# VectorE weights a group's rows ahead of adding the products of the group before it; layer 3 with a ring of 16 groups of gathered rows and four product banks

## The chip, the cores and the metric

The kernel runs on one core of a Trainium2 chip. The time is that of the whole kernel on the device, in microseconds (us); a profiled execution also gives a span, from its first to its last recorded instruction. PE is TensorE, PEld its weight load, DVE VectorE, ACT ScalarE, POOL GpSimd, SP the engine that issues most plain transfers.

## What is computed

Four graph layers on 3125 nodes with 256 features, 53,125 edges sorted by their target node, float32. Each layer normalises the nodes, applies ReLU and adds its result to `x`. Layers 2 and 3 are attention over the edges that enter a node, with eight heads; the change is in what these two share (first layer 2, then layer 3):

```python
scores = jnp.einsum('ehd,ehd->eh', Q[dst], K[src]) * SCALE
...
w = jnp.exp(scores - attn_max[dst])
attn_sum = jnp.zeros((n, H), w.dtype).at[dst].add(w)
w = w / (attn_sum[dst] + 1e-08)
msg = V[src] * w[:, :, None]
out = jnp.zeros((n, H, D), msg.dtype).at[dst].add(msg)
...
e = jax.nn.leaky_relu(s1[:, src] + s2[:, dst], ALPHA)
...
attn = ex / denom[:, dst]
msg = attn[:, :, None] * Wh[:, src]
out = jax.vmap(lambda m: jax.ops.segment_sum(m, dst, num_segments=N))(msg)
```

## The kernel before

The edges stand in 464 tiles of 128 edge slots (`ET`); a tile's edges all enter one block of 128 nodes. `attend` runs layer 2 (names with `t2`) and layer 3 (`t3`). Four tiles are a group (`GA`), 116 groups in all (`GROUPS`); four groups, 16 tiles, are a chunk, and a softmax is taken once for each of the 29 chunks. Every engine runs its own `work(it, k)` for step after step, k counting groups; `NA` = 8 steps are one pass of its loop. A step works on different groups at once:

- POOL gathers group k+1: four indirect transfers, one for each tile, from the table of the layer (L1231) into slot k+1 of `rows`, a ring of eight groups. Before it issues them it waits until the group eight back has been multiplied (`summed`, L1228).
- PE expands the target nodes' queries for group k+1 (L1244: one-hot matrix by three bf16 parts), and multiplies group k-6 (`LAG` = 6): two pairs of tiles, each pair two products into one of three PSUM banks `pM` (L1271). A product waits for the weighted rows (`weighted`), for the one-hot matrix `oh`, and for a free bank (`added`).
- VectorE scores group k (L1427 to L1434), adds the two pairs of products of group k-6 to the running sums `acc` (L1450), and weights the gathered rows of group k-5 in place (L1459, "weighting" below). The weights come as `pcols`.
- ScalarE makes the one-hot matrices: `oht` for group k+1 (L1300, L1304), `oh` for group k-4 (L1340, L1344).

The softmax of a chunk lies across two steps, called c4 = 0 and c4 = 1 (c4 is k % 4). In step 0 PE turns the scores (L1255), ScalarE copies them out as `lev` (L1319), VectorE bends them (layer 3, L1397), sweeps them twice (L1401, L1404), and, behind its sums, runs a serial chain of small operations on one partition (`chain`, L1364 to L1389, "the chain"). In step 1 PE turns its result `into` (L1261), ScalarE copies it as `enter` (L1323), VectorE raises the maxima (L1408 to L1415), ScalarE takes the exponential `prob` (L1328), PE multiplies group k-6 (in its queue ahead of the rest), spreads the factor (L1284 to L1286) and turns `prob` (L1288), and ScalarE copies that into `pcols` (L1331). VectorE can then weight the first group of that chunk, and scales the running sums by the factor (L1442) ahead of that group's sums. Each engine takes its instructions strictly in order.

Of the kernel before, what the change touches and what calls it, by code (L numbers as in the profile page):

```python
# [17 lines left out]
I32 = mybir.dt.int32  # L18
# [6 lines left out]
H = 8  # L25
# [14 lines left out]
NA = 2 * LONG // GA  # L40
GROUPS = ET // GA
BODY = GROUPS // NA
# [35 lines left out]
def build(nc, x, src, dst, edge_type_8, edge_weight, L0_gnn_weight, L1_gnn_weight, L2_gnn_Wq, L2_gnn_Wk,  # L78
# [18 lines left out]
    with top:  # L97
# [30 lines left out]
        src_idx = sb(top, "src_idx", [P, ET + 2 * LONG], I32)  # L128
# [164 lines left out]
        def constants_and_edges(w0, s_w0, s_zero):  # L293

            with ExitStack() as c:
# [118 lines left out]
                with nc.Block() as block:  # L414
# [76 lines left out]
                    def _(dve):  # L491
# [67 lines left out]
                        go(v.memset(src_idx[:, ET:ET + 2 * LONG], 0))  # L559
# [562 lines left out]
        def attend(tag, table_of, front, parts, whole_of=None, floor=None, scale=1.0, slope=None):  # L1122
# [5 lines left out]
            dots = front == D  # L1128
            wide = front + MW
            least = -3e38 if floor is None else floor  # L1130
            with ExitStack() as c:
# [3 lines left out]
                rows = sb(c, tag + "rows", [P, NA, GA, wide])  # L1135
                prod = sb(c, tag + "prod", [P, GA, D]) if dots else None
                idx = sb(c, tag + "idx", [P, NA, GA], I32)
# [19 lines left out]
                gathered = [sem(c, f"{tag}gathered{k}") for k in range(NA)]  # L1157
# [16 lines left out]
                def exists(it, k):  # L1174

                    return not isinstance(it, int) or 0 <= it * NA + k < GROUPS

                def tiles(it, k, i=0, n=GA):
                    return bass.ds(it * (NA * GA) + (k * GA + i), n)

                def bank(k, pair):

                    n = (k % NA) * 2 + pair
                    return 1 if n == 2 * NA - 1 else n % 3

                def free_after(k, pair):

                    n = (k % NA) * 2 + pair
                    return {1: 1, 2: 1, 2 * NA - 1: 1}.get(n, 2)
# [4 lines left out]
                def steps(eng, work):  # L1194

                    for k in range(NA):
                        work(0, k - 1)
                    with eng.Fori(1, BODY) as it:
                        for k in range(NA):
                            work(it, k - 1)  # L1200
                    for k in range(GROUPS % NA + LAG + 1):
                        work(BODY + k // NA, k % NA - 1)

                with nc.Block() as block:
                    @block.sync
                    def _(sp):
                        def load(it, k):
                            k += 1
                            if exists(it, k):
                                need(sp, oht_made, NA, it, k - 3)  # L1210
                                sp.dma_start(bl[:, k % 4, :], ldst_seq[bass.ds(it * (NA * GA * P) + k * (GA * P), GA * P)]
                                             .partition_broadcast(NP)).then_inc(bl_in[k % 4], 16)
                                if k % 4 == 0:
                                    s = k // 4
                                    need(sp, gap_made, 2, it, s - 1)
                                    for h in range(H):
                                        sp.dma_start(marks[h * LONG:(h + 1) * LONG, s, :],
                                                     planes[bass.ds(it * (2 * LONG) + s * LONG, LONG), :]
                                                     ).then_inc(marks_in[s], 16)
# [3 lines left out]
                    def _(pool):  # L1223
                        def gather(it, k):
                            k += 1
                            if exists(it, k):
                                pool.wait_ge(idx_made, it * NA + (k + 1))
                                need(pool, summed, NA * GA, it, (k - NA + 1) * GA)  # L1228
# [8 lines left out]
                    def _(pe):  # L1237
                        def expand(it, k):
                            own = owners(pe, own_d, it, k, NT, GA, NA * GA)
                            pe.wait_ge(oht_made, it * NA + (k + 1))  # L1240
                            need(pe, multiplied, NA, it, k - 1)
# [6 lines left out]
                        def work(it, k):  # L1248
# [3 lines left out]
                            if c4 == 0 and softmax_of_last:  # L1252
                                pe.wait_ge(known, it * NA + k)
                                need(pe, rescaled, 2, it, s)
                                nc.tensor.transpose(pB[:, 0:P], sc[:, at, :, :].rearrange("p h t -> p (h t)"), ident[:, :]  # L1255
                                                    ).then_inc(scores_turned, 1)
                            if c4 == 1 and softmax_of_last:
                                pe.wait_ge(into_made, it * 2 + (s + 1))
# [5 lines left out]
                            if exists(it, k - LAG):  # L1264
                                g = (k - LAG) % NA
                                pe.wait_ge(weighted, it * NA + (k - LAG + 1))
                                pe.wait_ge(oh_made, it * NA + (k - LAG + 1))
                                for i in range(GA):
                                    if i % 2 == 0:
                                        need(pe, added, NA * 2, it, (k - LAG) * 2 + i // 2 - free_after(g, i // 2))  # L1270
                                    nc.tensor.matmul(product(g, i // 2), oh[:, g % 4, i, :], rows[:, g, i, front:wide],  # L1271
                                                     start=i % 2 == 0, stop=i % 2 == 1).then_inc(summed, 1)
                            if c4 == 0 and softmax_of_last:
                                pe.wait_ge(ends_made, it * 2 + (s + 1))
# [4 lines left out]
                            if c4 == 1 and softmax_of_last:  # L1279
                                pe.wait_ge(factor_made, it * 2 + (s + 1))  # L1280
                                pe.wait_ge(oh_made, it * NA + (k - 4))
# [5 lines left out]
                                pe.wait_ge(prob_made, it * 2 + (s + 1))  # L1287
# [8 lines left out]
                    def _(act):  # L1296
                        def compare(it, k):
                            act.wait_ge(bl_in[k % 4], it * 32 + (16 * (k // 4) + 16))
                            need(act, oht_made, NA, it, k)
                            nc.scalar.activation(away[:, :], bl[:, k % 4, :], ACT.Abs, scale=-1.0, bias=iota_p[:, :]  # L1300
                                                 ).then_inc(away_made, 1)
                            act.wait_ge(away_made, it * NA + (k + 1))
                            need(act, expanded, NA, it, k - 1)
# [3 lines left out]
                        def work(it, k):  # L1307
# [4 lines left out]
                            if c4 == 0 and exists(it, k - 4):  # L1312
                                need(act, into_made, 2, it, s)
                                for to, of in ((cut_a[:, :, 1:LONG + 1], broken), (cut_b[:, :, 0:LONG], closed)):
                                    nc.scalar.activation(to, of[:, bass.ds(it * (2 * LONG) + s * LONG, LONG)]
                                                         .unsqueeze(1).to_broadcast([1, H, LONG]), ACT.Copy).then_inc(cuts_made, 1)
                                act.wait_ge(scores_turned, it * 2 + (s + 1))
                                need(act, gap_made, 2, it, s)
# [376 lines left out]
```

## Time and profile before

| | us |
|---|---|
| median of 3 runs | 3866.91 |
| lowest, highest | 3865.75, 3870.93 |
| profiled execution: time | 3874.74 |
| profiled execution: span | 3872.9 |

Layer 2's loop gathers from 1944 to 2706 us of the span, layer 3's from 3053 to 3803. Times of the trace count from the start of the span. "Idle before" a row is idle time of that engine just ahead of that instruction, with what ended it; "issue" is none that the profile shows. "x8" on a line of the trace counts instructions that follow each other; a product in float32 is two of them, on PE and PEld each. PEclk is the TensorE clock that was granted, 1.0 for 2.4 GHz and 0.5 for 1.2 GHz, as a mean.

### The profile page before, as it was taken

The page shows a single profiled execution, that of the slowest core. Times are in us where ns is not written, and L with a number is a line of the kernel's source. Part 1 is how long each engine was busy: PE and PEld are TensorE (multiplying, and loading weights), DVE is VectorE, ACT ScalarE, POOL GpSimd, SP SyncE. Part 2 cuts the span into 40 slices and gives each one's busy share as a digit, 9 for nine tenths or more (in the row PEclk, how much of TensorE's full clock was granted, in tenths as well). Part 3 has the DMA queues.
Part 4 walks back from the last instruction along what each step waited for, and adds up shares of the span by engine and source line. Part 5 has one row for each costly group of instructions (what it writes and reads, how often), then busy time and mean ns, then how long its engine had stood idle before and what let it go on. Part 6 is the DMA issues. An engine that isn't in the chain of part 4 may idle for free. (4 is left out here: it accounts for less than half of the span.)

```text
span 3872.9 us, 53878 instructions
## 1 busy us (share of the span) xinstructions
PE 2408.4 (62%) x9836; PEld 1689.1 (44%) x9837; DVE 2055.6 (53%) x4663; ACT 1338.6 (35%) x3167; POOL 2195.6 (57%) x1878
## 2 busy tenths in 40 slices
PE   1666666666438555555756777777564566666664
PEld 0444444444213333433445555555453444544553
DVE  5444444444253334333668888788635355555555
ACT  0322222222112000000345545455364555555552
POOL 1288888888701777776066666565000366666661
PEclk9966676666668777776879878778787776666665
DMA  6277777777665333334176666666000344444443
GB/s 209 57 104 102 102 103 101 103 101 103 80 205 229 104 104 104 104 104 89 74 205 194 188 184 188 183 186 172 22 0 6 111 116 109 112 113 110 113 111 60
DMA packets 268686, 461.54 MB, mean 119 GB/s; under 512 B 50660, under 2 KB 186990, under 8 KB 265311
## 3 DMA queue, kind: packets, MB, share of 16 engines
q0 software_dynamic: 149504, 310.86, 37.7%
q1 hardware_dynamic: 117534, 148.89, 12.5%
q10 hardware_dynamic: 1600, 1.28, 0.1%
q8 instruction: 14, 0.23, 0.0%
q14 instruction: 34, 0.27, 0.0%
HBM read 343.48 MB, written 117.38 MB: 119 GB/s over the span
## 5 line engine op out<-in xcount | busy, mean ns | idle before, releaser
L1020 POOL DMA_INDIRECT partial<-msg,idx x464 | 751.0, 1618 | 239.2 <-ACT msg L1002 111.3
L1231 POOL DMA_INDIRECT t3rows<-wh_table,t3idx x464 | 496.8, 1071 | 498.1 <-DVE t3idx L1462 245.1
L1231 POOL DMA_INDIRECT t2rows<-kv_table,t2idx x464 | 480.3, 1035 | 372.6 <-issue 168.9
L1073 POOL DMA_INDIRECT g1msg<-rel_table,g1idx x464 | 441.9, 952 | 324.5 <-DVE g1idx L1110 183.3
L1086 PE MATMUL g1pM<-g1msg,g1oh 128*128 128x256 f32 x928 | 339.8, 530 | 265.8 <-DMA g1msg<-rel_table,g1idx 228.6
L1271 PE MATMUL t3pM<-t3rows,t3oh 128*128 128x264 f32 x928 | 389.0, 590 | 153.3 <-DVE t3rows L1459 153.3
L983 PE MATMUL pE<-table,join 128*128 x928 | 397.5, 595 | 108.4 <-ACT join L996 105.0
L1086 PEld LDWEIGHTS g1pM<-g1msg,g1oh 128*128 128x128 f32 x928 | 233.1, 263 | 372.6 <-issue 199.1
L1271 PE MATMUL t2pM<-t2rows,t2oh 128*128 128x264 f32 x928 | 298.8, 476 | 111.1 <-DVE t2rows L1459 111.1
L1271 PEld LDWEIGHTS t3pM<-t3rows,t3oh 128*128 128x128 f32 x928 | 257.8, 291 | 227.4 <-issue 130.0
L983 PEld LDWEIGHTS pE<-table,join 128*128 128x128 f32 x928 | 226.0, 285 | 236.3 <-issue 215.9
L976 PE MATMUL pJ<-same,ohw 128*128 128x128 f32 x928 | 188.1, 365 | 187.5 <-DVE ohw L949 187.1
L1099 DVE TENSOR_TENSOR acc<-acc,g1pM 128x256 f32 x232 | 97.7, 421 | 364.4 <-PE g1pM L1086 346.9
L1002 ACT ACTIVATE msg<-pE 128x256 f32<-128x256 f32 x464 | 178.2, 384 | 304.8 <-PE pE L983 295.6
L1271 PEld LDWEIGHTS t2pM<-t2rows,t2oh 128*128 128x128 f32 x928 | 207.2, 235 | 167.6 <-issue 108.5
L976 PEld LDWEIGHTS pJ<-same,ohw 128*128 128x128 f32 x928 | 160.2, 260 | 258.4 <-DVE ohw L949 256.2
L636 ACT ACTIVATE rstd<-rstd 128x26 f32<-128x26 f32 x5 | 1.1, 226 | 758.8 <-DVE rstd L173 758.8
L960 DVE TENSOR_TENSOR idx<-where,spare 128x4 int32<-128x4 f32 x116 | 18.9, 163 | 443.1 <-DMA partial<-msg,idx 442.9
L1450 DVE TENSOR_TENSOR acc<-acc,t3pM 128x264 f32 x232 | 99.6, 429 | 277.7 <-PE t3pM L1271 265.7
L996 ACT ACTIVATE join<-pJ 128x512 f32<-128x512 f32 x116 | 69.3, 597 | 329.0 <-PE pJ L976 329.0
L1427 DVE TENSOR_TENSOR t2prod<-t2rows,t2pE 128x1024 f32<-128x1024 f32 x116 | 140.9, 1215 | 60.5 <-DMA t2rows<-kv_table,t2idx 40.3
L1459 DVE TENSOR_TENSOR t3rows<-t3rows,t3pcols 128x1056 f32<-128x1056 f32 x116 | 145.0, 1250 | 38.5 <-ACT t3pcols L1331 24.0
(355 smaller groups left out, 4807.3 us busy)
## 6 DMA issues: line engine op xcount, KB each, us to landing
bs<-src_seq SPq DMA_DIRECT2D x116, 256.0 KB
rel_table<-ry SPq DMA_DIRECT2D x26, 1024.0 KB
t2bl<-ldst_seq SPq DMA_DIRECT2D x116, 128.0 KB, 3.5
t3bl<-ldst_seq SPq DMA_DIRECT2D x116, 128.0 KB, 3.2
partial<-acc SPq DMA_DIRECT2D x4, 3328.0 KB
part<-partial SPq DMA_DIRECT2D x4, 3200.0 KB
partial<-msg,idx POOLq DMA_INDIRECT x464
g1msg<-rel_table,g1idx POOLq DMA_INDIRECT x464
```

What stands on the lines that cost most here:

```text
L976: ins = nc.tensor.matmul(pJ[q % 2][:, i * P:(i + 1) * P], ohw[:, q % 2, i, :], same[:, q % 2, i, :], start=True, stop=True)
L983: nc.tensor.matmul(pE[n % 2][:, 0:D], join[:, q % 2, i * P:(i + 1) * P], table[:, bass.ds(own[i], 1), :], start=True, stop=True).then_inc( ...
L1002: nc.scalar.activation(msg[:, q % R0, i, :], pE[n % 2][:, 0:D], ACT.Copy).then_inc(messaged, 1)
L1020: nc.gpsimd.indirect_dma_start(partial, bass.IndirectOffsetOnAxis(ap=idx[:, q % R0, i:i + 1], axis=0), msg[:, q % R0, i, :], None, compute ...
L1073: nc.gpsimd.indirect_dma_start(msg[:, q, i, :], None, rel_table, bass.IndirectOffsetOnAxis(ap=idx[:, q, i:i + 1], axis=0)).then_inc(filled ...
L1086: nc.tensor.matmul(product(q, i // 2), oh[:, q * G + i, :], msg[:, q, i, :], start=i % 2 == 0, stop=i % 2 == 1).then_inc(summed, 1)
L1099: v.tensor_tensor(at, at, product(q, pair).unsqueeze(1), ALU.add).then_inc(added, 1)
L1231: nc.gpsimd.indirect_dma_start(rows[:, k, i, :], None, table_of, bass.IndirectOffsetOnAxis(ap=idx[:, k, i:i + 1], axis=0)).then_inc(gather ...
L1271: nc.tensor.matmul(product(g, i // 2), oh[:, g % 4, i, :], rows[:, g, i, front:wide], start=i % 2 == 0, stop=i % 2 == 1).then_inc(summed, 1)
L1427: v.tensor_tensor(prod[:, :, :], rows[:, slot, :, 0:front], e, ALU.mult).then_inc(multiplied, 1)
L1450: v.tensor_tensor(a, a, product(k - LAG, pair).unsqueeze(1), ALU.add).then_inc(added, 1)
L1459: v.tensor_tensor(m, m, pc.unsqueeze(3).to_broadcast([P, GA, H, HB]), ALU.mult).then_inc(weighted, 1)
```

## The change

VectorE's step is put into another order. The adding becomes `add_up`, the weighting `weigh`, their bodies unchanged. In three of four steps `weigh` now stands ahead of `add_up`, and in the step with the chain thus ahead of the chain too; in step c4 = 1, where the weights of a new chunk are due only then, it stays at the end. This holds for both layers. Layer 3 alone gets `ring=16`, so that `NA`, the loop length and all counts by it become 16 (layer 2 keeps 8), and `banks=4` for the products; the expansion's PSUM tile shrinks there to make room for the bank. The padding of `src_idx` grows with the ring. The same counters with `ring` and `chunks` for `NA` and 2 are left out below.

```diff
-        def attend(tag, table_of, front, parts, whole_of=None, floor=None, scale=1.0, slope=None):
+        def attend(tag, table_of, front, parts, whole_of=None, ring=2 * LONG // GA, banks=3, floor=None, scale=1.0, slope=None):
...
+            chunks = ring // 4
+            body = GROUPS // ring
...
-                rows = sb(c, tag + "rows", [P, NA, GA, wide])
+                rows = sb(c, tag + "rows", [P, ring, GA, wide])
...
-                pE = [ps(c, f"{tag}pE{s}", [P, 2 * 512]) for s in range(2)]
-                pM = [ps(c, f"{tag}pM{s}", [P, 512]) for s in range(3)]
+                pE = [ps(c, f"{tag}pE{s}", [P, max(512, GA * front)]) for s in range(2)]
+                pM = [ps(c, f"{tag}pM{s}", [P, 512]) for s in range(banks)]
...
-                    n = (k % NA) * 2 + pair
-                    return {1: 1, 2: 1, 2 * NA - 1: 1}.get(n, 2)
+                    n = (k % ring) * 2 + pair
+                    return {1: 1, 2: 1, 2 * ring - 1: 1}.get(n, 2) if banks == 3 else banks - 1
...
-                                need(pool, summed, NA * GA, it, (k - NA + 1) * GA)
+                                need(pool, summed, ring * GA, it, (k - ring + 1) * GA)
...
-                            if exists(it, k - LAG):
-                                own = owners(dve, own_d, it, k - LAG, NT, GA, NA * GA)
...
-                                    v.tensor_tensor(a, a, product(k - LAG, pair).unsqueeze(1), ALU.add).then_inc(added, 1)
+                            if c4 != 1:
+                                weigh(it, k)
+                            add_up(it, k)
                             if c4 == 0 and exists(it, k - 4):
-                                dve.wait_ge(ends_turned, it * 2 + (s + 1))
+                                dve.wait_ge(ends_turned, it * chunks + (s + 1))
                                 chain(it, s)
-                            if exists(it, k - LAG + 1):
-                                g = (k - LAG + 1) % NA
...
+                            if c4 == 1:
+                                weigh(it, k)
...
-            attend("t3", wh_table, H, s2_parts, whole_of=s2, slope=0.2)
+            attend("t3", wh_table, H, s2_parts, whole_of=s2, ring=16, banks=4, slope=0.2)
```

What this moves on VectorE is shown at three places of layer 3 (`t3pM0` to `t3pM3` are the banks, `t3pE` the expansion, `t3sc` the scores; L1459 of before is L1415 now, L1450 is L1407). First a step c4 = 3, in the code behind the loop. Before, it scored, added two products, weighted, and went on to the bend of the next step:

```order
L1433 TENSOR_TENSOR t3sc<-t3rows,t3pE1 128x4x8
L1434 COPY t3idx<-src_idx 128x4
L897 TENSOR_LOAD own_d
L1450 ISA
L1450 TENSOR_TENSOR acc<-acc,t3pM2 128x264
L1450 ISA
L1450 TENSOR_TENSOR acc<-acc,t3pM0 128x264
L1459 TENSOR_TENSOR t3rows<-t3rows,t3pcols 128x4x264
L1397 SCALAR_TENSOR_TENSOR t3lev<-t3lev 128x128
```

The same step of the changed kernel:

```order
L1459 TENSOR_TENSOR t3sc<-t3rows,t3pE1 128x4x8
L1460 COPY t3idx<-src_idx 128x4
L1415 TENSOR_TENSOR t3rows<-t3rows,t3pcols 128x4x264
L895 TENSOR_LOAD own_d
L1407 ISA
L1407 TENSOR_TENSOR acc<-acc,t3pM2 128x264
L1407 ISA
L1407 TENSOR_TENSOR acc<-acc,t3pM3 128x264
L1423 SCALAR_TENSOR_TENSOR t3lev<-t3lev 128x128
```

The weighting (`t3rows<-t3rows,t3pcols`) has moved past both sums. Second, VectorE in step c4 = 0 of the loop, ahead of the chain. Before:

```order
L1434 COPY t3idx<-src_idx 128x4
L897 ISA
L897 TENSOR_LOAD own_d
L1447 REGISTER_ALU
L1172 REGISTER_ALU
L1450 ISA
L1450 TENSOR_TENSOR acc<-acc,t3pM0 128x264
```

and now:

```order
L1460 COPY t3idx<-src_idx 128x4
L1415 TENSOR_TENSOR t3rows<-t3rows,t3pcols 128x4x264
L895 ISA
L895 TENSOR_LOAD own_d
L1404 REGISTER_ALU
L1172 REGISTER_ALU
L1407 ISA
L1407 TENSOR_TENSOR acc<-acc,t3pM0 128x264
```

Here too the weighting has come ahead of the sums, and so ahead of the chain that follows them. Third, VectorE from the end of that chain into step c4 = 1. Before:

```order
L1387 TENSOR_SCALAR t3drop<-t3drop 1x8
L1362 REGISTER_ALU
L1389 TENSOR_SCALAR t3ahead<-t3ahead_of 1x8
L1459 TENSOR_TENSOR t3rows<-t3rows,t3pcols 128x4x264
L1408 SCALAR_TENSOR_TENSOR t3fwd<-t3marks,t3enter,t3top_of 128x128
```

and now:

```order
L1387 TENSOR_SCALAR t3drop<-t3drop 1x8
L1362 REGISTER_ALU
L1389 TENSOR_SCALAR t3ahead<-t3ahead_of 1x8
L1434 SCALAR_TENSOR_TENSOR t3fwd<-t3marks,t3enter,t3top_of 128x128
L1436 REGISTER_ALU
```

Between the chain and the raise that needs `enter` no weighting is left.

## Rows read from the trace of the kernel before

**Rows 1.** The page's first part: busy time, share of the span, instructions.

```profile
PE 2408.4 (62%) x9836; PEld 1689.1 (44%) x9837; DVE 2055.6 (53%) x4663; ACT 1338.6 (35%) x3167; POOL 2195.6 (57%) x1878
```

**Rows 2.** Layer 2, layer 3: PE, PEld, DVE, ACT, POOL busy, PEclk, DMA, GB/s.

```profile
1980.00:2728.00 748.00, 531.07 (x2553) 398.13 (x2553) 609.31 (x1115) 402.14 (x975) 452.79 (x435) 0.82 0.65 181
...
3087.00:3826.00 739.00, 493.14 (x2543) 369.53 (x2543) 384.60 (x1032) 399.32 (x974) 471.11 (x437) 0.65 0.43 109
```

**Rows 3.** Groups by line from 2900 us on: busy, mean ns, idle before and releasers.

```profile
L1231 POOL DMA_INDIRECT t3rows<-wh_table,t3idx x464 | 496.8, 1071 | 498.1 <-DVE t3idx L1462 245.1 <-issue 156.8 <-PE t3pM L1271 94.7
...
L1271 PE MATMUL t3pM<-t3rows,t3oh 128*128 128x264 f32 x928 | 389.0, 590 | 153.3 <-DVE t3rows L1459 153.3
...
L1450 DVE TENSOR_TENSOR acc<-acc,t3pM 128x264 f32 x232 | 99.6, 429 | 277.7 <-PE t3pM L1271 265.7 <-issue 9.6 <-DVE acc L1450 0.4
...
L1433 DVE TENSOR_TENSOR t3sc<-t3rows,t3pE 128x32 f32<-128x32 f32 x116 | 23.4, 202 | 54.9 <-DMA t3rows<-wh_table,t3idx 54.7
```

**Rows 4.** The tiles t3pcols and t2pcols: duration min/median/max, first to last start.

```profile
L1331 ACT ACTIVATE t3pcols<-t3pB x29: 277/278/278, 3086.7 to 3826.0; 128x128 f32<-128x128 f32 x29
...
L1331 ACT ACTIVATE t2pcols<-t2pB x29: 277/278/278, 1980.4 to 2727.9; 128x128 f32<-128x128 f32 x29
```

**Rows 5.** ScalarE in layer 3, in order of time: start, duration, operation, [idle before].

```profile
3400.99 0.28 ACT L1331 ACTIVATE t3pcols<-t3pB 128x128 f32<-128x128 f32 x1 [3.47 <-PE t3pB L1288]
...
3411.51 0.25 ACT L1319 ACTIVATE t3lev<-t3pB 128x128 f32<-128x128 f32 x1
...
3426.74 0.28 ACT L1331 ACTIVATE t3pcols<-t3pB 128x128 f32<-128x128 f32 x1 [4.59 <-PE t3pB L1288]
...
3438.82 0.28 ACT L1319 ACTIVATE t3lev<-t3pB 128x128 f32<-128x128 f32 x1 [1.46 <-PE t3pB L1255]
...
3454.41 0.28 ACT L1331 ACTIVATE t3pcols<-t3pB 128x128 f32<-128x128 f32 x1 [4.51 <-PE t3pB L1288]
```

**Rows 6.** VectorE in the same chunk of layer 3, in order of time.

```profile
3438.75 1.25 DVE L1459 TENSOR_TENSOR t3rows<-t3rows,t3pcols 128x1056 f32<-128x1056 f32 x1
...
3439.92 0.28 DVE L1397 SCALAR_TENSOR_TENSOR t3lev<-t3lev 128x128 f32<-128x128 f32 x1
...
3442.48 0.43 DVE L1450 TENSOR_TENSOR acc<-acc,t3pM 128x264 f32 x1 [1.12 <-PE t3pM L1271]
...
3444.25 0.43 DVE L1450 TENSOR_TENSOR acc<-acc,t3pM 128x264 f32 x1 [1.34 <-PE t3pM L1271]
...
3447.26 0.16 DVE L1389 TENSOR_SCALAR t3ahead<-t3ahead_of 1x8 f32<-1x8 f32 x1
```

**Rows 7.** PE's products in layer 3 (x8 is four products), in order of time.

```profile
3412.20 2.04 PE L1271 MATMUL t3pM<-t3rows,t3oh 128*128 128x264 f32 x8 [1.31 <-DVE t3rows L1459]
...
3428.44 3.88 PE L1271 MATMUL t3pM<-t3rows,t3oh 128*128 128x264 f32 x8 [1.51 <-DVE t3rows L1459]
...
3434.28 3.88 PE L1271 MATMUL t3pM<-t3rows,t3oh 128*128 128x264 f32 x8 [1.66 <-DVE t3rows L1459]
...
3438.33 0.45 PE L1255 MATMUL t3pB<-ident,t3sc 128*128 128x128 f32 x1
...
3440.13 3.88 PE L1271 MATMUL t3pM<-t3rows,t3oh 128*128 128x264 f32 x8 [1.35 <-DVE t3rows L1459]
...
3448.72 3.88 PE L1271 MATMUL t3pM<-t3rows,t3oh 128*128 128x264 f32 x8 [0.81 <-DVE t3rows L1459]
```

**Rows 8.** POOL's gathers in layer 3, in order of time.

```profile
3437.79 0.95 POOL L1231 DMA_INDIRECT t3rows<-wh_table,t3idx  x1 [0.30 <-issue]
...
3439.04 1.78 POOL L1231 DMA_INDIRECT t3rows<-wh_table,t3idx  x1 [0.30 <-issue]
```

**Rows 9.** VectorE and PE in a chunk of layer 2, in order of time.

```profile
2338.18 1.22 DVE L1427 TENSOR_TENSOR t2prod<-t2rows,t2pE 128x1024 f32<-128x1024 f32 x1 [0.79 <-DMA t2rows<-kv_table,t2idx]
...
2345.51 3.88 PE L1271 MATMUL t2pM<-t2rows,t2oh 128*128 128x264 f32 x8 [0.89 <-DVE t2rows L1459]
```

**Rows 10.** VectorE at the start of the block behind layer 3.

```profile
3846.53 0.35 DVE L1479 TENSOR_SCALAR acc<-acc 128x208 f32<-128x208 f32 x1 [1.37 <-PEq L118]
```

More of the change, by code:

```diff
@@ L1194, in steps @@
                 def steps(eng, work):
-                    for k in range(NA):
+                    for k in range(ring):
                         work(0, k - 1)
-                    with eng.Fori(1, BODY) as it:
-                        for k in range(NA):
+                    with eng.Fori(1, body) as it:
+                        for k in range(ring):
                             work(it, k - 1)
-                    for k in range(GROUPS % NA + LAG + 1):
-                        work(BODY + k // NA, k % NA - 1)
+                    for k in range(GROUPS % ring + LAG + 1):
+                        work(body + k // ring, k % ring - 1)
                 with nc.Block() as block:
@@ L1252, in work @@
                             if c4 == 0 and softmax_of_last:
-                                pe.wait_ge(known, it * NA + k)
-                                need(pe, rescaled, 2, it, s)
+                                pe.wait_ge(known, it * ring + k)
+                                need(pe, rescaled, chunks, it, s)
                                 nc.tensor.transpose(pB[:, 0:P], sc[:, at, :, :].rearrange("p h t -> p (h t)"), ident[:, :]
@@ L1330, in work @@
-                                need(act, weighted, NA, it, k - 9)
+                                act.wait_ge(probs_turned, it * chunks + (s + 1))
+                                need(act, weighted, ring, it, k - 9)
                                 nc.scalar.activation(pcols[:, at, :, :].rearrange("p h t -> p (h t)"), pB[:, 3 * P:4 * P],
@@ L1373, in chain @@
                                                     ALU.add, ALU.max))
-                            need(dve, into_turned, 2, it, s)
+                            need(dve, into_turned, chunks, it, s)
                             for j, of in ((0, ahead_of[:, :, 0:LONG]), (1, behind_of[:, :, 1:LONG + 1])):
-                                ins = v.tensor_tensor(into[:, j, :, :], of, starts[:, bass.ds(it * (2 * LONG) + (s * LONG + j), LONG)]
+                                ins = v.tensor_tensor(into[:, j, :, :], of, starts[:, bass.ds(it * (chunks * LONG) + (s * LONG + j), LONG)]
                                                       .unsqueeze(1).to_broadcast([1, H, LONG]), ALU.add)
@@ L1389, in chain, with add_up, weigh @@
                             v.tensor_scalar(ahead[:, :, 0], ahead_of[:, :, LONG], least, None, ALU.max).then_inc(into_made, 1)
+                        def add_up(it, k):
+                            if exists(it, k - LAG):
+                                own = owners(dve, own_d, it, k - LAG, NT, GA, ring * GA)
+                                if (k - LAG) % 4 == 0:
+                                    r = (k - LAG) // 4
+                                    dve.wait_ge(factors_spread, it * chunks + (r + 1))
+                                    need(dve, added, ring * 2, it, (k - LAG) * 2)
+                                    a = acc[:, bass.ds(own[0], 1), :].rearrange("p t (h d) -> p (t h) d", h=H)
+                                    v.tensor_tensor(a, a, pB[:, 2 * P:2 * P + H].unsqueeze(2).to_broadcast([NP, H, HB]),
+                                                    ALU.mult).then_inc(rescaled, 1)
+                                    dve.wait_ge(rescaled, it * chunks + (r + 1))
+                                for pair in range(2):
+                                    n = (k - LAG) * 2 + pair
+                                    dve.wait_ge(summed, it * (ring * GA) + (2 * n + 2))
+                                    need(dve, added, ring * 2, it, n)
+                                    a = acc[:, bass.ds(own[2 * pair], 1), :]
+                                    v.tensor_tensor(a, a, product(k - LAG, pair).unsqueeze(1), ALU.add).then_inc(added, 1)
+                        def weigh(it, k):
+                            if exists(it, k - LAG + 1):
+                                g = (k - LAG + 1) % ring
+                                dve.wait_ge(pcols_made, it * chunks + ((k - LAG + 1) // 4 + 1))
+                                m = rows[:, g, :, front:wide].rearrange("p g (h d) -> p g h d", h=H)
+                                pc = pcols[:, g // 4 % 2, :, (g % 4) * GA:(g % 4 + 1) * GA].rearrange("p h t -> p t h")
+                                v.tensor_tensor(m, m, pc.unsqueeze(3).to_broadcast([P, GA, H, HB]), ALU.mult).then_inc(weighted, 1)
                         def work(it, k):
@@ L1461, in _ @@
-                        for k in range(NA):
+                            if c4 == 1:
+                                weigh(it, k)
+                        for k in range(ring):
                             v.tensor_copy(idx[:, k, :], src_idx[:, k * GA:(k + 1) * GA]).then_inc(idx_made, 1)
```

148 lines of the change are left out of this document (64 added, 84 removed).

## The prediction

> **What bounds the kernel now.** I read the page first, then the busy time of the two edge loops, then single chunks of them in order of time. On the page no engine is full: PE is busy 62% of the span, POOL 57%, VectorE 53% [rows 1]. The change touches only the two loops of `attend`, layer 2 and layer 3, so the rest of the span (here some 2200 us) stays.
>
> In the windows of the two loops each engine again has idle time: in layer 2 VectorE is busy 609 of 748 us, in layer 3 no engine reaches 500 of 739 us, and PE's granted clock is 0.65 there against 0.82 in layer 2 [rows 2]. The groups of layer 3 show who waits: VectorE 277.7 us ahead of the sums (265.7 for PE's products), PE 153.3 us for the weighting, POOL 94.7 us for products that free a slot of the ring [rows 3]. These are three sides of one ring: weighting, product, sum, next weighting.
>
> The beat of both loops is the chunk of four groups, one softmax each. ScalarE's `pcols` (L1331) ends a softmax 29 times per layer; its first and last start give (2727.9-1980.4)/28 = 26.70 us per chunk in layer 2 and (3826.0-3086.7)/28 = 26.40 us in layer 3 [rows 4]. A chunk has three legs, and I follow the one that starts at 3426.74 in layer 3:
>
> Leg 1, `pcols` to `lev` (L1319). ScalarE has three rounds of one-hot work in its queue ahead of `lev`. Where PE is quick they alone set the leg: 3400.99 to 3411.51 = 10.52 us, with no idle time noted ahead of `lev`. Where PE runs cold `lev` comes 12.08 us after `pcols`, 1.46 us of it waiting for PE [rows 5]. PE is late because its product starts only when VectorE has weighted, and VectorE weights only after the sums of the product before: products begin at 3428.44 and 3434.28, 5.84 us apart, of which 3.88 are product and 1.66 a wait for the weighting [rows 7].
>
> Leg 2, `lev` to the end of VectorE's serial chain (L1389): 3438.82 to 3447.42 = 8.60 us. The sums of this step wait 1.12 and 1.34 us in it, and the bend of the scores starts only when the weighting at 3438.75 is through [rows 5, 6].
>
> Leg 3, chain end to the next `pcols`: 3447.42 to 3454.41 = 6.99 us [rows 5, 6]. VectorE weights before anything else, so PE waits 0.81 us for it and starts the last product at 3448.72, 1.30 us after the chain [rows 7]; factor and probabilities queue behind that product.
>
> **The change, part by part.** No arithmetic is added or removed. Three edits:
>
> 1. *Weighting ahead of the sums* (both layers, three steps of four). PE then finds its next product ready. In leg 1 of layer 3 PE runs product, expansion, product without a gap: from the row at 3434.28 to the turning of the scores at 3438.33 is 4.05 us for one product with its expansion at the low clock [rows 7]. From the first product, 1.70 us after `pcols`, two of these end at 9.8 us and the turn of the scores (0.45) at 10.25: inside ScalarE's 10.52. So leg 1 becomes 10.53 us in every chunk, cold or not. What limits it next is ScalarE.
>
> Leg 2 is now VectorE's own work: `lev` itself, 0.28 [rows 5], and a hop, say 0.33 us; from the bend to where the sums are due 3442.48-1.12-3439.92 = 1.44 us; the weighting, moved ahead of the chain, 1.25; from the first sum through the chain 0.46 + (3447.42-3444.25) = 3.63 us [rows 6]. Together 6.65 us. At the low clock the product that these sums need starts at 10.25 and its second half is added 4.12 us later in the row (3444.25 against 3440.13), 14.4 us after `pcols`, which makes the leg some 7.0 [rows 6, 7]. I take 6.85, the middle, as the clock differs from chunk to chunk.
>
> Leg 3 loses the weighting between chain and product: without that wait of 0.81 us PE starts about 0.5 us after the chain instead of 1.30 [rows 7]. 6.99-0.81 = 6.18 us. VectorE itself now idles some 0.7 us there for `enter`, which was covered by the weighting; PE's product ends later than what follows on VectorE, so that is free.
>
> Sum for layer 3: 10.53+6.85+6.18 = 23.6 us a chunk against 26.40, 28 x 2.8 = 78 us. At the end of the layer four products stand without a new softmax between; three weightings of 1.25 us leave the path there, 4 us more.
>
> 2. *Ring of 16.* The gather of a group waited for the product eight groups back; now sixteen. In rows: POOL's 94.7 us of waiting for products and VectorE's 54.7 us for gathered rows [rows 3] have no cause left, except in the first chunk, where POOL starts from nothing. It is needed for the 23.6, not a gain beside it. POOL's own pace: one gather is 0.95 us and 0.30 to the next [rows 8], 16 x 1.25 = 20.0 us a chunk. But a gather that meets the weighting is stretched: the one at 3439.04 takes 1.78 us, from inside a weighting that ends at 3440.00 [rows 6, 8]. With POOL always at work each of the four weightings can catch one: by the mean of 1071 ns, 20.0 + 16 x 0.12 = 22.0 us; if all four catch at 0.83 us, 23.4. Both are under 23.6, by little. The Trainium skill ("SBUF — State Buffer", section "Who interferes with whom") says that a VectorE instruction with both inputs in SBUF contends with a GpSimd instruction that reads SBUF; the trace agrees with 1.78 us against 0.95. The same section infers that a `tensor_tensor` leaves descriptor generation alone; the measured 1.78 us decides against that here.
>
> 3. *Four product banks.* A product needs the sum of three pairs before it, not two; in the rows PE's waits are for the weighting, not for sums [rows 3], so I put it at nothing. Without it PE could stall on a sum by at most one, 0.43 us.
>
> *Layer 2* has the new order alone. VectorE is the bound there: it is busy 81% of that window [rows 2]. The weighting moves ahead of the chain: +1.25 us a chunk. Back come 0.89 us in leg 3, PE's wait ahead of the product at 2345.51 [rows 9], and part of the waits that the later arrival covers: up to 0.79 us for gathered rows at 2338.18 [rows 9]. The ring stays at eight, and the group waited for there is freed by the first product of the chunk, which does not move. I take half of the 0.79: 1.25-0.89-0.4, about 0 a chunk; bounds -0.43 and +0.36, 28 times -12 and +10 us. Its end gains three weightings as well, 4 us; I take -2 for the layer.
>
> A doubled loop body in layer 3: I found no idle time at the loop's back edge now. As bound I take the 1.37 us that VectorE stood idle at a jump into another block [rows 10], seven times, 10 us; forecast 0.
>
> Total: 78+4+2 = 84 us off the profiled execution's 3874.74 us, 3790.7. That execution lies 7.8 us above the median of the runs, 3866.91; so the forecast is 3866.91-84 = **3783 us**.
>
> **Rivals.**
> *POOL becomes the bound of layer 3.* For it: POOL's pace of 22.0 to 23.4 us is within 0.2 to 1.6 us of the chunk forecast. Against: its ring now lets it run ten steps ahead. By 0.87 us lost at each of 116 weightings, 464 x 1.25 + 101 = 681 us of gathers from 3053: last gather near 3734, not 3801.9, and the layer 68 us shorter: 3867-70 = 3797. Chance 0.12. The Trainium skill's rule on two SBUF inputs, cited above, is the one behind this case.
>
> *The product after the chain finds the full clock.* At 2.4 GHz a product is 2.04 us, at 1.2 GHz 3.88 [rows 7]; the one after the chain is the slow one in the chunks read in both layers [rows 7, 9]. If a denser PE kept the clock, each chunk of layer 2 would lose 1.8 us more, 52 us, and layer 3 would run into POOL at 22 to 23: 3783-52-15 = 3716. Against: with products done earlier PE idles longer ahead of the turn of `into`, not shorter. Chance 0.07.
>
> *Only half of layer 3 comes.* Leg 1 was 10.52 already in chunks with quick products, and leg 2 may stay bound by PE's cold product: then leg 3's 0.81 and some 0.7 a chunk remain, 28 x 1.5 = 42 us: 3825. Chance 0.15.
>
> *Slower: the weighting ahead of the chain is paid and nothing returns.* The chain then starts 1.2 us later in each of 57 chunks, +68 us: 3935. It decides if PE starts the last product no earlier than now after the chain and `lev` comes no earlier, that is if legs 1 and 3 together give less than 1.2 us. In layer 3 the waits of 1.12 and 1.34 us in leg 2 speak against it [rows 6]; in layer 2 little does. Chance 0.05; in layer 2 alone it costs 34 us of the gain, which the range takes in.
>
> *Nothing happens* (ScalarE's and POOL's pace hide all): 0.03.
>
> **How the numbers follow.** The forecast has 0.58; its own range is the sum of the bounds (layer 3 from 68, POOL's case, to 89, with leg 2 at 6.65; layer 2 from -16 to +10; jumps up to 10), 3762 to 3819. With the POOL case inside it and the half case, 8 in 10 lie in 3748 to 3828. This kernel's measurement tells about 0.2%, 8 us, from no change. Faster: all cases but the last two, less what unknown costs may take of the half case, 0.90; same 0.04; slower 0.06.
>
> **What would show it.** Right: `lev` 10.5 us after `pcols` in every chunk of layer 3; VectorE's wait for products well under 265.7 us and its wait for gathers only at the start of layer 3; the last product of a chunk about 0.5 us after the chain end; layer 3's chunk at 23 to 24 us, layer 2's at 26.4 to 27.2. POOL's gathers back to back, with more of them near 1.8 us. Wrong: a layer 2 chunk over 27.2 us; a layer 3 in which VectorE waits for gathered rows throughout; products after the chain at 2.04 us; idle time on an engine every sixteen steps.

## The result and the profile after

| | before | after |
|---|---|---|
| median, us | 3866.33 (4 runs) | 3775.18 (4 runs) |
| lowest to highest | 3860.78 to 3870.93 | 3760.90 to 3777.49 |
| profiled execution: time, span | 3874.74, 3872.9 | 3775.08, 3773.1 |

The ratio is 0.9759, 95% interval 0.9741 to 0.9778: 91 us less by the medians, 99.7 between the two profiled executions, of which the trace gives: the chunks of layer 3 -84.1, its end -7.0, the chunks of layer 2 -0.2, its end -6.1; the other 2.3 us lie elsewhere. The tiles that mark the chunks [rows 4] are now:

```profile
L1331 ACT ACTIVATE t3pcols<-t3pB x29: 277/277/278, 3078.0 to 3733.2; 128x128 f32<-128x128 f32 x29
...
L1331 ACT ACTIVATE t2pcols<-t2pB x29: 277/278/278, 1978.6 to 2726.0; 128x128 f32<-128x128 f32 x29
```

That is (3733.2-3078.0)/28 = 23.40 us a chunk in layer 3, and 26.69 in layer 2, as before. The windows of layer 2 and layer 3 [rows 2]:

```profile
1980.00:2726.00 746.00, 533.73 (x2546) 395.19 (x2544) 611.26 (x1114) 399.71 (x971) 461.39 (x434) 0.83 0.66 181
3078.00:3733.00 655.00, 477.41 (x2551) 355.59 (x2548) 379.07 (x1032) 397.62 (x974) 457.97 (x437) 0.72 0.50 124
```

In layer 3 every engine is busy about as long as before, in 84 us less; what went is waiting. The groups of layer 3 [rows 3] name it (L1407 are the sums, L1459 the scoring now):

```profile
L1231 POOL DMA_INDIRECT t3rows<-wh_table,t3idx x464 | 483.8, 1043 | 388.2 <-DVE t3idx L1471 244.8 <-issue 132.2 <-PE t3pM L1271 8.4
L1271 PE MATMUL t3pM<-t3rows,t3oh 128*128 128x264 f32 x928 | 348.7, 539 | 43.1 <-DVE t3rows L1415 42.8
...
L1407 DVE TENSOR_TENSOR acc<-acc,t3pM 128x264 f32 x232 | 99.2, 428 | 129.5 <-PE t3pM L1271 119.5 <-DVE acc L1407 2.3 <-DVE acc L1399 2.2
...
L1459 DVE TENSOR_TENSOR t3sc<-t3rows,t3pE 128x32 f32<-128x32 f32 x116 | 23.0, 198 | 43.3 <-DMA t3rows<-wh_table,t3idx 29.3 <-issue 14.0
```

VectorE's wait for products fell from 265.7 to 119.5 us, PE's for the weighting from 153.3 to 42.8, POOL's for a free slot from 94.7 to 8.4. A new entry stands in the last row: 14.0 us of "issue". Two chunks of layer 3 on ScalarE, in order of time, show where it belongs:

```profile
3193.51 0.28 ACT L1331 ACTIVATE t3pcols<-t3pB 128x128 f32<-128x128 f32 x1 [3.99 <-PE t3pB L1288]
...
3203.95 0.25 ACT L1319 ACTIVATE t3lev<-t3pB 128x128 f32<-128x128 f32 x1
...
3216.81 0.28 ACT L1331 ACTIVATE t3pcols<-t3pB 128x128 f32<-128x128 f32 x1 [3.98 <-PE t3pB L1288]
...
3225.23 0.72 ACT L1300 ACTIVATE t3away<-t3bl,iota_p 128x512 bf16<-128x512 bf16 x1 [2.93 <-issue]
...
3230.38 0.25 ACT L1319 ACTIVATE t3lev<-t3pB 128x128 f32<-128x128 f32 x1
```

The first chunk goes as forecast: `lev` 10.44 us after `pcols`, the next `pcols` 23.30 after the last. In the second, ScalarE stands still for 2.93 us with nothing to wait for, and leg 1 takes 13.57 us. VectorE in the same two chunks:

```profile
3204.24 0.29 DVE L1423 SCALAR_TENSOR_TENSOR t3lev<-t3lev 128x128 f32<-128x128 f32 x1 [2.11 <-ACT t3lev L1319]
...
3205.60 1.25 DVE L1415 TENSOR_TENSOR t3rows<-t3rows,t3pcols 128x1056 f32<-128x1056 f32 x1
3206.77 0.99 DVE L1407 TENSOR_TENSOR acc<-acc,t3pM 128x264 f32 x2
...
3210.53 0.16 DVE L1389 TENSOR_SCALAR t3ahead<-t3ahead_of 1x8 f32<-1x8 f32 x1 [0.26 <-DVE t3drop L1387]
...
3226.14 0.21 DVE L1459 TENSOR_TENSOR t3sc<-t3rows,t3pE 128x32 f32<-128x32 f32 x1 [3.08 <-issue]
```

Leg 2 is 3203.95 to 3210.69 = 6.74 us, its two sums back to back. VectorE has such an idle time too, 3.08 us. Such a pair stands in five chunks, 94 us apart: every four chunks, where the loop of 16 steps jumps back. PE in the first chunk starts its last product 0.42 us after the chain's end:

```profile
3202.04 0.30 PE L1255 MATMUL t3pB<-ident,t3sc 128*128 128x128 f32 x1
...
3211.11 3.88 PE L1271 MATMUL t3pM<-t3rows,t3oh 128*128 128x264 f32 x8
```

The legs as means over the 28 chunks, worked out from all starts of L1331 and L1319 and ends of L1389, for the two kernels and those of the experiments:

| us | layer 3: legs 1, 2, 3 | chunk | layer 2: legs 1, 2, 3 | chunk |
|---|---|---|---|---|
| before | 11.22, 8.43, 6.76 | 26.40 | 11.90, 8.14, 6.66 | 26.70 |
| after | 11.05, 6.58, 5.77 | 23.40 | 11.00, 9.92, 5.77 | 26.69 |
| new order alone | 10.52, 7.86, 5.68 | 24.05 | 11.10, 9.97, 5.83 | 26.90 |
| ring and banks alone | 11.39, 7.16, 6.84 | 25.39 | 11.58, 8.56, 6.81 | 26.94 |
| after, layer 3 straight | 10.39, 6.42, 5.77 | 22.57 | 11.04, 9.96, 5.80 | 26.80 |
| before, long body | 11.55, 7.81, 6.52 | 25.88 | 11.38, 8.55, 6.53 | 26.46 |
| new order, long body | 11.33, 7.66, 5.50 | 24.50 | 11.15, 9.92, 5.62 | 26.69 |
| weighting behind chain | 11.04, 6.21, 6.80 | 24.05 | 10.99, 8.93, 6.55 | 26.47 |
| the same, early loads | 10.97, 5.57, 6.67 | 23.21 | 11.44, 8.82, 6.62 | 26.88 |
| two ahead | 10.42, 5.88, 5.61 | 21.90 | 11.25, 9.93, 5.52 | 26.70 |

Each row is one execution. Layer 2 has the same code in the kernel before, with ring and banks alone and with the long body in the old order, and its chunk lies between 26.46 and 26.94 us there, so a difference of less than half a microsecond in that column shows nothing by itself. The profiled execution before, 3874.74 us, is slow for its kernel and that of the long body in the old order, 3852.61, is fast for its own: they lie 22 us apart, the medians 3 us.

### The profile page after: what moved, and what is told of

It is laid out like the page before. It is cut to its first block and busy times, and to the rows that moved or that the text cites. A ratio compares the mean times of both kernels' runs of the same rounds, so it can differ in the third digit from the quotient of the medians.

```text
span 3773.1 us, 53612 instructions
## 1 busy us (share of the span) xinstructions
PE 2393.7 (63%) x9836; PEld 1670.6 (44%) x9837; DVE 2052.6 (54%) x4671; ACT 1335.6 (35%) x3167; POOL 2192.1 (58%) x1878
## 5 line engine op out<-in xcount | busy, mean ns | idle before, releaser
L1231 POOL DMA_INDIRECT t3rows<-wh_table,t3idx x464 | 483.8, 1043 | 388.2 <-DVE t3idx L1471 244.8
L1231 POOL DMA_INDIRECT t2rows<-kv_table,t2idx x464 | 490.3, 1057 | 364.8 <-issue 171.6
L981 PE MATMUL pE<-table,join 128*128 x928 | 410.1, 613 | 107.2 <-ACT join L994 105.0
L1271 PE MATMUL t3pM<-t3rows,t3oh 128*128 128x264 f32 x928 | 348.7, 539 | 43.1 <-DVE t3rows L1415 42.8
L981 PEld LDWEIGHTS pE<-table,join 128*128 128x128 f32 x928 | 235.2, 296 | 238.7 <-issue 218.0
L974 PE MATMUL pJ<-same,ohw 128*128 128x128 f32 x928 | 180.3, 354 | 183.3 <-DVE ohw L947 182.0
L1271 PEld LDWEIGHTS t3pM<-t3rows,t3oh 128*128 128x128 f32 x928 | 235.7, 267 | 99.9 <-issue 37.6
L974 PEld LDWEIGHTS pJ<-same,ohw 128*128 128x128 f32 x928 | 152.5, 249 | 254.0 <-DVE ohw L947 250.7
L1407 DVE TENSOR_TENSOR acc<-acc,t3pM 128x264 f32 x232 | 99.2, 428 | 129.5 <-PE t3pM L1271 119.5
L1415 DVE TENSOR_TENSOR t3rows<-t3rows,t3pcols 128x1056 f32<-128x1056 f32 x116 | 145.3, 1254 | 35.8 <-ACT t3pcols L1331 23.2
```

The costliest lines, as they stand in the source:

```text
L974: ins = nc.tensor.matmul(pJ[q % 2][:, i * P:(i + 1) * P], ohw[:, q % 2, i, :], same[:, q % 2, i, :], start=True, stop=True)
L981: nc.tensor.matmul(pE[n % 2][:, 0:D], join[:, q % 2, i * P:(i + 1) * P], table[:, bass.ds(own[i], 1), :], start=True, stop=True).then_inc( ...
L1231: nc.gpsimd.indirect_dma_start(rows[:, k, i, :], None, table_of, bass.IndirectOffsetOnAxis(ap=idx[:, k, i:i + 1], axis=0)).then_inc(gather ...
L1407: v.tensor_tensor(a, a, product(k - LAG, pair).unsqueeze(1), ALU.add).then_inc(added, 1)
L1415: v.tensor_tensor(m, m, pc.unsqueeze(3).to_broadcast([P, GA, H, HB]), ALU.mult).then_inc(weighted, 1)
```

## The experiments

The theory after the result: the order shortens legs 2 and 3, the ring keeps gathered rows from being late in leg 2, and the longer loop body costs the idle time at its jump. The rivals: the gain is the ring's, or the idle time is something else. Ratios are to the kernel before, with 95% intervals.

**Order alone: ring and banks as before.**

```diff
-attend("t3", ..., ring=16, banks=4, slope=0.2)
+attend("t3", ..., slope=0.2)
```

> The new order of VectorE in both layers, layer 3 with the old ring of 8 and three banks. My theory (order shortens the legs of layer 3, the ring is needed so that rows are there in time): layer 2 as in the changed kernel, 26.7 us a chunk; layer 3 between, 24.8 to 25.6 us a chunk, VectorE waiting for gathered rows in most chunks; total 3820 to 3845 us. Rival 'the order does it all': 3775. Rival 'the ring does it all': 3866.

3797.11 us, 0.9831 (0.9804 to 0.9857): better than expected. The scoring's row in layer 3:

```profile
L1459 DVE TENSOR_TENSOR t3sc<-t3rows,t3pE 128x32 f32<-128x32 f32 x116 | 23.7, 205 | 106.8 <-DMA t3rows<-wh_table,t3idx 104.0 <-PE t3pE L1244 2.5
```

With a ring of 8 VectorE waits 104.0 us for gathered rows, and leg 2 is 7.86 us instead of 6.58. Most of the gain is the order's, 1.7% of the 2.4%; no "issue" entry is left in this row.

**Ring and banks alone: the old order.**

```diff
-if c4 != 1:
-    weigh(it, k)
 add_up(it, k)
...
-if c4 == 1:
-    weigh(it, k)
+weigh(it, k)
```

> The old order of VectorE, layer 3 with the ring of 16 and four banks. My theory: the legs stay as before (pcols to lev 10.5 or 12 us, lev to chain end 8.4, chain end to pcols 6 to 7), some 20 us of waits for gathered rows go, and the longer loop body costs some 17 us at its back edges: 3850 to 3872 us. Rival 'the ring does it all': 3775 to 3790.

3850.48 us, 0.9966 (0.9946 to 0.9985), the time as expected. The legs were not: they were to stay, but leg 2 of layer 3 is 7.16 us instead of 8.43, and the chunk 25.39 instead of 26.40. ScalarE's idle time is there in the old order too, five times:

```profile
3248.61 0.72 ACT L1300 ACTIVATE t3away<-t3bl,iota_p 128x512 bf16<-128x512 bf16 x1 [2.76 <-issue]
```

**Straight code: the changed kernel without a loop in layer 3.**

```diff
-with eng.Fori(1, body) as it:
+for it in range(1, body):
     for k in range(ring):
         work(it, k - 1)
```

> The changed kernel with layer 3 written out as straight code, no loop. My theory (ScalarE and VectorE stand idle some 3 us at each of six passes because the body of 16 steps is fetched anew at its back edge): the six chunks of 25.3 to 26.6 us in layer 3 fall to 22 to 23.3, 17 us in all, 3755 to 3762 us. Rival 'the stall has another cause (marks, gathers, clock)': 3775, with the long chunks still there.

3754.07 us, 0.9721 (0.9699 to 0.9743), a microsecond under the expected range. No "issue" idle time above 1.8 us is left on ScalarE or VectorE, and the chunk is 22.57 us: 0.83 a chunk, 23 us, came back (21 us by the medians, 15 by the two ratios). Besides the five jumps this removes a sixth long chunk, at the loop's end, where ScalarE waited 2.62 us for SP's transfer of `bl`.

**Long body in the old order: layer 3's 8 steps twice in a pass.**

```diff
-with eng.Fori(1, BODY) as it:
-    for k in range(NA):
-        work(it, k - 1)
+with eng.Fori(0, (BODY - 1) // 2) as two:
+    for half in range(2):
+        for k in range(NA):
+            work(two * 2 + (1 + half), k - 1)
```

> The kernel before, with layer 3's loop body of 8 steps written twice, so 16 steps a pass; order, ring and banks as before. My theory (length of the body): idle time of 2 to 3 us on ScalarE and VectorE appears at each of six back edges, 10 to 18 us slower, 3876 to 3885. Rival 'the ring causes the stall, not the body': 3866.

3860.24 us, 0.9997 (0.9982 to 1.0013): the price was expected and did not come, but the idle time did, five times 2.21 to 3.22 us. ScalarE (L1328 is `lev` here, L1340 `pcols`):

```profile
3189.44 0.72 ACT L1309 ACTIVATE t3away<-t3bl,iota_p 128x512 bf16<-128x512 bf16 x1 [2.69 <-issue]
...
3196.12 0.25 ACT L1328 ACTIVATE t3lev<-t3pB 128x128 f32<-128x128 f32 x1
...
3208.41 0.28 ACT L1340 ACTIVATE t3pcols<-t3pB 128x128 f32<-128x128 f32 x1 [3.69 <-PE t3pB L1297]
```

So the length of the body makes the idle time: ring, order and banks are those of before. From `lev` to `pcols` it is 12.29 us here against 15.23 and 15.59 in the two chunks of [rows 5]: PE catches up while the others stand. The stopped chunks still take 27.4 us as a mean, the other 23 only 25.55 (26.40 is the mean before). That the others got quicker is not shown: all 28 chunks together differ by 15 us, the two profiled executions by 22. How much of the idle time was paid in the old order stays open.

**Long body in the new order, ring 8.** The same edit to the kernel with the order alone.

> The kernel with the new order alone (ring 8, three banks in both layers, 3797 us), its 8-step body of layer 3 written twice in one pass of the loop, so that the pass is as long as the changed kernel's. In the order before, the same edit left 2.2 to 3.2 us of idle time at five jumps back on ScalarE and cost nothing, as leg 2 got 2 us shorter in those chunks. Theory: in the new order leg 1 hangs on ScalarE and leg 2 on VectorE's own work, so that nothing takes the stall in, and six or seven times 2.5 to 3 us are paid: 3810 to 3818. Rival: the waits for gathered rows in leg 2 that a ring of 8 leaves (104 us) take it in: 3794 to 3802.

3809.15 us, 0.9870 (0.9850 to 0.9890), 12 us above that kernel and just under the theory's range. Chunk 24.50 against 24.05, in five chunks 27.3 to 27.8 with 14.8 to 15.5 us of leg 1. The idle time is paid in the new order, in part: leg 2 of those chunks is 6.5 to 6.8 us instead of 7.6, probably because the gathers catch up meanwhile.

**Three banks.**

```diff
-return {1: 1, 2: 1, 2 * ring - 1: 1}.get(n, 2) if banks == 3 else banks - 1
+return ({1: 1, 2: 1, 2 * ring - 1: 1} if ring == 8 else {0: 1, 1: 1}).get(n, 2)
...
-attend("t3", ..., ring=16, banks=4, slope=0.2)
+attend("t3", ..., ring=16, slope=0.2)
```

> The changed kernel with three product banks in layer 3 instead of four (the ring stays at 16). The prediction put the fourth bank at nothing, since PE waited for weightings and not for sums. Theory: 3775 us within 5 us of the changed kernel, and layer 3's chunk at 23.4 us. Rival: with the sums now behind the weighting each sum comes up to 1.25 us later, PE then waits for a free bank, one to three times a chunk at up to 0.43 us: 12 to 36 us slower, 3787 to 3811, and PE's idle time ends on VectorE's sums.

3782.4 us, 0.9791 (0.9768 to 0.9814), whose interval overlaps that of the change; layer 3's chunk is 23.40 us in both. The bank is worth nothing that shows. The two profiled executions are 9.7 us apart, and all of it lies ahead of layer 3's first `pcols` (3087.8 against 3078.0), 6 us of it in the chunks of layer 2 (26.91), which the edit does not touch.

**The weighting behind the chain again, in that one step.**

```diff
-if c4 != 1:
+if c4 > 1:
     weigh(it, k)
...
-if c4 == 1:
+if c4 < 2:
     weigh(it, k)
```

> The changed kernel, except that in the step with the chain the weighting goes back behind the chain, in both layers; in the other two steps it stays ahead of the sums. Theory (the prediction's terms): leg 2 gets 1.25 us shorter and leg 3 about 0.8 to 0.9 us longer, in both layers, so a chunk changes by -0.4 us or, where the waits in layer 2 come back, by 0: 3752 to 3775 us, layer 3's leg 3 at 7.0 us. Rival: starting the product early after the chain is what the gain hangs on, as the delay shifts PE's whole leg 1 as well: 3795 us or more.

3789.17 us, 0.9805 (0.9781 to 0.9829): between theory and rival. Layer 2 behaved (leg 2 -0.99, leg 3 +0.78), but leg 2 of layer 3 got only 0.37 us shorter instead of 1.25. VectorE there:

```profile
3469.84 0.29 DVE L1460 COPY t3idx<-src_idx 128x4 int32 x1
3471.00 1.00 DVE L1407 TENSOR_TENSOR acc<-acc,t3pM 128x264 f32 x2 [0.87 <-issue]
...
3474.64 1.24 DVE L1415 TENSOR_TENSOR t3rows<-t3rows,t3pcols 128x1056 f32<-128x1056 f32 x1
```

Where the weighting stood there is now 0.87 us of idle time, and leg 3 is 1.03 us longer. Over the layer VectorE's waits ahead of the sums that the profile puts down to "issue" are (us in total, times, longest):

```profile
DVE acc L1407 <- issue: 16.0, 25, 1.0
```

That is 0.6 us a chunk; 0.87 is one of the longer ones. In front of the sums stand the register load of the four owner blocks (`owners`) and the register instructions behind it. To test them:

**The loads of the owner blocks at the start of the step.** On top of the kernel above:

```diff
 def work(it, k):
+    own = owners(dve, own_d, it, k - LAG, NT, GA, ring * GA) if exists(it, k - LAG) else None
...
-def add_up(it, k):
+def add_up(it, k, own):
     if exists(it, k - LAG):
-        own = owners(dve, own_d, it, k - LAG, NT, GA, ring * GA)
```

> The kernel with the weighting behind the chain in both layers (3789 us, layer 3's chunk 24.05 us), and the loads of the four owner blocks that the sums need (the register loads ahead of the sums) put at the start of VectorE's step. In that kernel VectorE stood idle 0.87 us, put down to issue, ahead of the sums of the chain step; the weighting stood there in the changed kernel. Theory: that idle time is the loads, and the weighting covered it. It goes, leg 2 falls from 6.2 to about 5.4 us, the chunk to 23.2 us, the time to 3763 to 3772 us. Rival: the loads hold up the start of the step as much as they held up the sums, or something else is behind the idle time: 3785 to 3795 us, chunk 24.0 us.

3777.7 us, 0.9783 (0.9763 to 0.9803). The idle time is gone:

```profile
3447.21 0.18 DVE L1459 TENSOR_TENSOR t3sc<-t3rows,t3pE 128x32 f32<-128x32 f32 x1
...
3447.47 0.43 DVE L1406 TENSOR_TENSOR acc<-acc,t3pM 128x264 f32 x1
```

Leg 2 falls to 5.57 us and the chunk to 23.21, as the theory said, and the 16.0 us of "issue" ahead of the sums to 2.1 (8 us more of it stand ahead of the scoring, 22.8 against 14.7). The time does not fall as far: layer 2 pays 0.45 us a chunk in leg 1 (11.44 against 10.99), where VectorE's "issue" waits ahead of the scoring grow from 2.5 to 12.7 us over the layer; the loads now hold up VectorE, its bound. The load itself is one instruction, not the whole of the wait (its row in the kernel without the early loads, over all layers: duration in ns min/median/max, first to last start):

```profile
L895 DVEq TENSOR_LOAD <-own_d x348: 339/344/397, 1239.1 to 3754.8; - x174
```

So 0.34 us are the load; the rest is the register instructions that follow it.

**Two ahead: straight code, the chain step's weighting one step earlier.**

```diff
-if c4 != 1:
+early = ring == 16
+if c4 > 1 or c4 == 0 and not early:
     weigh(it, k)
 add_up(it, k)
+if c4 == 3 and early:
+    weigh(it, k + 1)
```

> The changed kernel with layer 3 written out as straight code (3754 us when run alone) and, in layer 3, the weighting of the step with the chain done one step earlier, at the end of step c4 = 3, where VectorE waits about 2 us for the copy of the scores. Leg 2 then holds no weighting and leg 3 none either. Theory: leg 2 loses 1.1 to 1.25 us in every chunk, 22.6 becomes 21.4 us, 31 to 35 us off: 3719 to 3725. Rival: POOL's pace takes over at 21.3 us and more a chunk, or the sums then wait for PE's product: at most 0.5 us a chunk is left, 3740 to 3750.

3739.88 us, 0.9686 (0.9663 to 0.9709), at the rival's edge and 14 us below straight code alone. The first two chunks and the last, with 23.5 to 23.8 us, wait for gathered rows, 3.15 us of it at 3677.23. In the other 25 the mean chunk is 21.70 us against 22.53, 0.83 instead of the 1.1 to 1.25 of the theory. Leg 2 lost 0.70 us and not the whole weighting: 0.26 us a chunk come back as a wait of the first sum, put down to "issue"; the rest is not accounted for. Leg 3 lost 0.12. Both sides had a part.

**Two ahead, and layer 2's weighting behind the chain.** As two experiments above, in layer 2 alone.

> The kernel just before (two ahead, straight code, in layer 3), and in layer 2 the weighting of the step with the chain put back behind the chain, where it stood before the change. Theory: layer 2's chunk changes by -0.36 to +0.43 us, so within -10 to +12 us of the kernel just before, likeliest 0 to -5. Rival: layer 2 was slowed by 1.25 us a chunk and got nothing back in its legs: 35 us faster.

3731.08 us, 0.9653 (0.9623 to 0.9684), the fastest here. Against the kernel just before it the intervals overlap, and layer 2's chunk is 26.62 against 26.70: no difference is shown.

**The same with early loads.**

> The fastest kernel so far (layer 3 straight code with weighting two ahead, layer 2 with the weighting behind the chain, 3731 us) with the same early loads of the owner blocks. Theory: in straight code the sums of the chain step wait only 0.16 us, put down to issue, so 28 times 0.1 to 0.2 us, 3 to 6 us off: 3724 to 3729. Rival: POOL's pace, 21.5 us a chunk against 21.7 to 21.9, leaves nothing: 3728 to 3736.

3750.02 us, 0.9713 (0.9693 to 0.9733): slower, which neither side expected. Gathers and scoring in layer 3:

```profile
L1236 POOL DMA_INDIRECT t3rows<-wh_table,t3idx x464 | 494.4, 1066 | 386.2 <-DVE t3idx L1479 245.1 <-issue 133.5 <-PE t3pM L1276 7.6
...
L1464 DVE TENSOR_TENSOR t3sc<-t3rows,t3pE 128x32 f32<-128x32 f32 x116 | 23.6, 204 | 90.0 <-DMA t3rows<-wh_table,t3idx 89.7 <-issue 0.2
```

A gather takes 1066 ns as a mean, in the kernel above 1045: 21 ns times 464 is 10 us, and VectorE's wait for rows is 89.7 instead of 38.9 us, spread over the whole layer. POOL is the bound of layer 3 here. Its gathers overlap a weighting less often, 157 times against 174, but those that do take 1.29 us as a mean instead of 1.20; why is not settled.

## Why the prediction was right, and where it missed

The forecast was 3783 us; 3775 came, inside the range, with the sign as forecast and the main mechanism, the weighting ahead of the sums, shown by the order alone. Several terms missed and made up for each other, so that the closeness is in part luck. Step by step:

*Leg 1, 10.53 us in every chunk*: 10.4 to 10.8 in 21 of 28, 7.92 in the last; six were 13.2 to 14.1 (the jumps, below).

*Leg 2, 6.85*: 6.58 as a mean. The weighting ahead of the sums did more than move: it covers the register work ahead of the sums, some 0.6 us a chunk, which in [rows 6] lay under the 1.12 us that the profile puts down to PE. The working had no term for it.

*Leg 3, 6.18*: 6.1 to 6.3 in 17 chunks; in 11 the clock rose from 1.2 to 2.4 GHz during the last product (3.5 to 3.8 us instead of 3.89) or just behind it, and the leg was 5.0 to 5.9, the mean 5.77. No term stood for that rise. The full-clock rival did not come: no such product of layer 3 took less than 3.5 us, and in layer 2, behind the first, less than 2.5.

*The product 0.5 us after the chain*: 0.42.

*The back edge, forecast 0 with a bound of 10 us*: **this step failed**. The jump back of the short body said nothing of the longer one. Five jumps and the loop's end cost 0.83 us a chunk, 23 us by the traces and 15 to 21 by the runs, instead of 0. Idle time every sixteen steps was one of the prediction's own signs of being wrong, and it came. The chunk of 23.6 us was met (23.40) by luck, because legs 1 to 3 came out 1.0 us shorter than forecast without it (22.57).

*The ring, "needed for the 23.6, not a gain beside it"*: without it the chunk is 24.05, and by itself it brings 0.34% with the old order, against a forecast of nothing. Its worth in the new order (with the banks) is 1.10 us a chunk where both kernels have the long body (24.50 against 23.40), 0.65 against the short body. The wait for gathered rows was to stay only at the start, and did: the 29.3 us left all lie before 3110 us.

*POOL's pace, 22.0 to 23.4*: gathers from 3044.2 to 3670.5, 626.3/463 x 16 = 21.6 us. The weighting does meet them:

```profile
3204.72 1.11 POOL L1231 DMA_INDIRECT t3rows<-wh_table,t3idx  x1 [0.30 <-issue]
3206.14 1.54 POOL L1231 DMA_INDIRECT t3rows<-wh_table,t3idx  x1 [0.30 <-issue]
```

The 156 gathers that overlap a weighting took 1.21 us as a mean, the other 308 0.96; in the kernel before it was 1.29 and 0.95. The prediction expected more gathers near 1.8 us, and that missed: those over 1.5 us fell from 57 to 41, the mean from 1071 to 1043 ns. POOL became the bound throughout the layer only with early loads on top of two ahead.

*Four banks, nothing*: shown.

*Layer 2, a zero sum a chunk of +1.25-0.89-0.4*: it was +1.78 in leg 2, -0.89 in leg 3, -0.90 in leg 1. The sum came out and one of its terms did not: the -0.4 was to be waits for gathered rows, but in the windows of [rows 2] these stay (24.7 us before, 24.6 after), while VectorE's waits for products ahead of its sums fall from 17.5 to 2.2 us.

*The ends, 4 us each (2 booked for layer 2 in all)*: 7.0 and 6.1. From the last `pcols` to the division it was 20.49 us in layer 3 and is 13.51 (3733.19 to this row):

```profile
3746.70 0.35 DVE L1488 TENSOR_SCALAR acc<-acc 128x208 f32<-128x208 f32 x1 [1.42 <-PEq L116]
```

The working counted three weightings of 1.25 us, but waits for PE's products went too.

## What to carry to other kernels

Put an in-place preparation for the next product ahead of the sums of the last one, and look at what else it then covers: here some 0.6 us of register work, which came out as idle time when the preparation went back. A longer loop body is an edit of its own: price its jump back on the engine that leads there, as the same stop cost nothing that the runs show in one order and 12 to 23 us in another. When a leg goes, look again at the pace of the engine behind it: gathers at 21.6 us a chunk were no bound at 23.4, and at some 22 they were one, when 21 ns more for each was enough.

## What the runs showed of the hardware

A loop pass of 16 steps stops ScalarE for 2.2 to 3.5 us at each of five jumps back, in kernels of either order and either ring, and VectorE beside it, in the changed kernel for 2.7 to 3.1 us; passes of 8 steps and straight code do not. The page's list of transfers has the instructions that the engines load (packets, MB):

```profile
q14 instruction: 90, 0.74, 0.1%
q8 instruction: 18, 0.29, 0.0%
```

Before, these are 34 packets with 0.27 MB and 14 with 0.23; with the long body in the old order 96 and 18; in straight code 63 and 37, with no such stop. Their times in the trace fit the stops. In layer 3 of the kernel before, none starts between 3136 and 3782 us, while its loop runs. In the changed kernel they go on through the loop and bunch at each jump: around the stop above two start at 3223.4 and 3223.8 us, and ScalarE goes on at 3225.23. The Trainium skill ("Runtime: NRT & Kernel Launch", section "Instruction fetch mechanics") says that a taken branch to a target outside the current two-page window of instructions must fetch it by DMA before execution goes on, while code in sequence is fetched ahead. The traces agree, at 2.2 to 3.5 us a jump.
